# Transposing the expert weights on TensorE instead of VectorE in a macaron block

## The diff under test

The transposition of `comb` moves from VectorE (one instruction a row, in blocks of 32x32, which leaves a row in four groups of 16 partitions) to TensorE (four transposes a row into PSUM, `pe_transpose_comb`), and ScalarE copies the result to SBUF (`act_copy_ct`). `c_rows` then holds a row as 16 partitions of 512 tokens, so that it is stored by one DMA instead of four; `comb` loses its padding from 16 to 32 columns and its memset; the first spread is one 512-column matmul an expert instead of four of 128 columns, one block later. `bc_rows` of the state-space stage shares the memory of `c_rows`, with waits for that. The copy of a pair's rows comes at steps 31 and 33 of its schedule (24 and 26 for rows 2 and 3 of the first pass), where the VectorE transposes came at step 28 (20).

```diff
--- before.py
+++ after.py
@@ -14,7 +14,6 @@
 D = 128
 BATCH, SEQ = 8, 512
 TT = SEQ // P
-Q = 32
 E, NSH = 16, 2
 NE = E + NSH
 BLOCKS = BATCH * NE
@@ -98,8 +97,7 @@
             pass
         act_lo = sb("act_lo", [P, LAG, SEQ], F32R)
         out_t = sb("out_t", [P, SEQ])
-        c_rows = sb("c_rows", [P, 2, P])
-        bc_rows = sb("bc_rows", [4 * NS, SEQ])
+        c_rows = sb("c_rows", [4 * NS, 2, SEQ])
         c_ring = sb("c_ring", [P, C_SLOTS, SEQ])
         c_dram = nc.dram_tensor("c_dram", (2, BATCH, E, SEQ), FP32, kind="Internal").ap()
         c2_dram = nc.dram_tensor("c2_dram", (BATCH, NS, SEQ), FP32, kind="Internal").ap()
@@ -120,7 +118,7 @@
         tie_at = sb("tie_at", [P, 2 * TT, E])
         picked = sb("picked", [P, 2 * TT, E])
         total = sb("total", [P, 2 * TT])
-        comb = sb("comb", [P, 2 * TT, Q])
+        comb = sb("comb", [P, 2 * TT, E])
 
         w_in_sb = sb("w_in_sb", [P, 2, P])
         w_tap = sb("w_tap", [P, 2, TAPS, P])
@@ -257,10 +255,10 @@
 HEAD_POOL = (102, 127, 129)
 HEAD_ACT = (105, 106, 109, 113, 117, 120, 124, 125, 128, 131, 132, 133, 135, 137)
 HEAD_PE = (108, 111, 112, 115, 116, 119, 122, 123, 127, 130, 133, 134)
-FRONT_DVE = {41: 1, 43: 1, 45: 1, 54: 2, 55: 2, 56: 2, 57: 2, 58: 2, 59: 1, 60: 1, 61: 1, 62: 1}
+FRONT_DVE = {41: 1, 43: 1, 45: 1, 54: 2, 55: 2, 56: 2, 57: 2, 58: 2, 59: 1, 60: 1, 61: 1}
 FRONT_POOL = (44, 58)
-FRONT_ACT = (46, 48, 50, 52, 54, 56)
-FRONT_PE = (49, 51, 52)
+FRONT_ACT = (46, 48, 50, 52, 54, 56, 62)
+FRONT_PE = (49, 51, 52, 61)
 
 
 class Setup:
@@ -495,16 +492,15 @@
 
 
 
-Prep = namedtuple("Prep", "apply turn copy logits scores route")
-SLOW = Prep((6, 7), (8, 10), (9, 11), 13, 14, {15 + n: 1 for n in range(14)})
-QUICK = Prep((5, 6), (7, 9), (8, 10), 12, 13, {14 + n: 2 for n in range(7)})
+Prep = namedtuple("Prep", "apply turn copy logits scores route comb_turn comb_copy")
+SLOW = Prep((6, 7), (8, 10), (9, 11), 13, 14, {15 + n: 1 for n in range(13)}, (30, 32), (31, 33))
+QUICK = Prep((5, 6), (7, 9), (8, 10), 12, 13, {14 + n: 2 for n in range(7)}, (23, 25), (24, 26))
 
 
 class Ffn:
 
 
     FIRST_STEPS, ROUTE_STEPS = 27, 25
-    STORED = 16 * P // Q
     PAIRED = {2: 9, 4: 37, 6: 73}, {2: 1, 4: 37, 6: 73}
 
     def __init__(self, nc, ctx, m, p, setup, norm, c_dram, out):
@@ -527,7 +523,8 @@
         self.xt_copied, self.logits_ready, self.tanh_ready, self.score_ready = (
             sem("xt_copied"), sem("logits_ready"), sem("tanh_ready"), sem("score_ready"))
         self.x_hi_ready, self.x_lo_ready = sem("x_hi_ready"), sem("x_lo_ready")
-        self.comb_ready, self.ct_turned, self.ct_stored = sem("comb_ready"), sem("ct_turned"), sem("ct_stored")
+        self.comb_ready, self.ct_ready, self.ct_copied, self.ct_stored = (
+            sem("comb_ready"), sem("ct_ready"), sem("ct_copied"), sem("ct_stored"))
         self.c_loaded = [sem(f"c_loaded{n}") for n in range(C_SLOTS)]
         self.route_step = sem("route_step")
         self.stored = sem("stored") if out is not None else None
@@ -563,17 +560,14 @@
     def load_weights_of_rows(self, sp):
         m = self.m
         rows = None if self.out is None else self.out.rearrange("b (t p) d -> b p t d", p=P)
-        c_parts = self.c_dram.rearrange("b e (t q k) -> b q e t k", t=TT, k=Q)
 
         def store_row(r):
-            sp.wait_ge(self.ct_turned, r + 1)
-            for q in range(P // Q):
-                sp.dma_start(c_parts[r, q], m["c_rows"][q * Q:q * Q + E, r % 2].rearrange("e (t k) -> e t k", t=TT)
-                             ).then_inc(self.ct_stored, 16)
+            sp.wait_ge(self.ct_copied, r + 1)
+            sp.dma_start(self.c_dram[r], m["c_rows"][0:E, r % 2, :]).then_inc(self.ct_stored, 16)
 
         store_row(0)
         for r in range(BATCH):
-            sp.wait_ge(self.ct_stored, self.STORED * (r + 1))
+            sp.wait_ge(self.ct_stored, 16 * (r + 1))
             for e in range(2 if self.p == 0 and r == 0 else 0, E):
                 if self.mamba and r == 0 and e < C_SLOTS:
                     sp.wait_ge(self.mamba.mul_done, ALL_PAIRS - RING + e // 2 + 1)
@@ -653,6 +647,12 @@
         nc.scalar.activation(self.route_score(r, rows).rearrange("p t e -> p (t e)"), flat(m["th"]), ACT.Copy, scale=0.5, bias=0.5
                              ).then_inc(self.score_ready, 1)
 
+    def act_copy_ct(self, ae, r):
+        nc, m = self.nc, self.m
+        ae.wait_ge(self.ct_ready, r + 1)
+        need(ae, self.ct_stored, 16 * (r - 1))
+        nc.scalar.activation(m["c_rows"][0:E, r % 2], self.misc[0:E, :], ACT.Copy).then_inc(self.ct_copied, 1)
+
     def act_read_acc(self, ae, i):
         ae.wait_ge(self.down_done, (i + 1) * NE)
         need(ae, self.ot_ready, i)
@@ -682,6 +682,10 @@
         self.act_scores(ae, 0, 2)
         yield
         self.act_high_x(ae, 0)
+        yield
+        ae.wait_ge(self.mamba.c_stored, 16 * BATCH)
+        ae.wait_ge(self.mamba.parts_ready, BATCH)
+        self.act_copy_ct(ae, 0)
         yield
 
     def act_blocks(self, ae):
@@ -706,6 +710,8 @@
                         ae.wait_ge(self.comb_ready, 1)
                     nc.scalar.activation(self.s_bank[:, g % 2], self.h_bank[:, g % 2], ACT.Silu
                                          ).then_inc(self.sg_ready, 1)
+                if self.p == 0 and g == 2:
+                    self.act_copy_ct(ae, 0)
                 for j in ([g - 2] if g > 1 else []) + ([g - 1, g] if g == BLOCKS - 1 else []):
                     ae.wait_ge(self.act_ready, j + 1)
                     need(ae, self.down_done, j - LAG + 1)
@@ -719,6 +725,8 @@
                     self.act_copy_xt(ae, 1)
                 if self.p == 0 and g == 5:
                     self.act_scores(ae, 1, 1)
+                if g == (1 if self.p else 15):
+                    self.act_copy_ct(ae, 1)
                 r, step = self.step_of(g)
                 at = self.steps_of(r)
                 if step in at.apply:
@@ -727,6 +735,8 @@
                     self.act_copy_xt(ae, r + at.copy.index(step))
                 if step == at.scores:
                     self.act_scores(ae, r, 2)
+                if step in at.comb_copy:
+                    self.act_copy_ct(ae, r + at.comb_copy.index(step))
                 if k == 6 and i + 1 < BATCH:
                     self.act_high_x(ae, i + 1)
                 yield
@@ -746,7 +756,7 @@
             m[n][:, 0:nt * m[n].shape[1] // (2 * TT)] for n in (
                 "biased pair_sum g_score g_ge g_gt masked top8 above tied n_above tie_at picked total").split())
         g_rank, g_in = m["g_rank"][:, 0:nt * GROUPS], m["g_in"][:, 0:nt * GROUPS]
-        score, comb = self.route_score(r, rows), m["comb"][:, tiles, 0:E]
+        score, comb = self.route_score(r, rows), m["comb"][:, tiles]
         if r == 0:
             part = lambda n: self.scratch[:, n * nt * E:(n + 1) * nt * E].rearrange("p (t e) -> p t e", t=nt)
             rest = lambda n: self.scratch[:, 3 * nt * E:3 * nt * E + nt * n]
@@ -836,15 +846,10 @@
         s.settle()
         s.do(nc.vector.reciprocal(total, total_too))
         s.settle()
+        need(dve, self.ct_ready, r + rows - 2)
         nc.vector.scalar_tensor_tensor(comb, weighted, ROUTE_SCALE, total.unsqueeze(2).broadcast_to([P, nt, E]),
                                        ALU.mult, ALU.mult).then_inc(self.comb_ready, 1)
         assert s.n == (self.ROUTE_STEPS if r else self.FIRST_STEPS), s.n
-        yield
-        dve.wait_ge(self.comb_ready, b + 1)
-        for n in range(r, r + rows):
-            need(dve, self.ct_stored, self.STORED * (n - 1))
-            nc.vector.transpose(m["c_rows"][:, n % 2], m["comb"][:, TT * (n % 2):TT * (n % 2 + 1)].rearrange(
-                "p t e -> p (t e)")).then_inc(self.ct_turned, 1)
         yield
 
     def dve_front(self, dve):
@@ -909,7 +914,7 @@
                     self.dve_add(dve, i - 1, self.misc)
                 if self.p == 0 and 6 <= g < 14:
                     next(routing, None)
-                    if g < 11:
+                    if g < 10:
                         next(routing, None)
                 if g == 9 and self.p == 0:
                     self.setup.wait_row(dve, 2)
@@ -949,17 +954,22 @@
                                     m["router_sb"][:, :], start=True, stop=True)
         last.then_inc(self.logits_ready, 1)
 
+    def pe_transpose_comb(self, pe, r):
+        nc, m = self.nc, self.m
+        self.onto_misc(pe, self.ct_copied, r + 1)
+        pe.wait_ge(self.comb_ready, self.rows_before(r) + 1)
+        for t in range(TT):
+            last = nc.tensor.transpose(self.misc[0:E, t * P:(t + 1) * P], m["comb"][:, TT * (r % 2) + t, :],
+                                       m["ident"][:, :])
+        last.then_inc(self.ct_ready, 1)
+
     def pe_spread_first(self, pe):
 
         self.onto_misc(pe, self.w_done, 1)
-        pe.wait_ge(self.ct_turned, 1)
+        pe.wait_ge(self.ct_copied, 1)
         for e, dst in enumerate((self.misc, self.acc)):
-            for q in range(P // Q):
```

(20 more changed lines are left out.)

## What the kernel has to compute

```python
# x: [8, 512, 128]; ffn = 16 routed experts + 2 shared, F = 128; attn = selective scan (Mamba), 16 states
x = x + 0.5 * ffn(layernorm(x))
x = x + attn(layernorm(x))
x = x + 0.5 * ffn(layernorm(x))

def ffn(x):                                   # x: [T, 128]
    scores = sigmoid(x @ router_w.T)          # [T, 16]
    s = scores + bias
    # best 2 of 4 groups (sum of the two best in each), then the 4 best experts in them
    topk_idx = top_k(where(group_mask, s, -1), 4)
    tw = scores[topk_idx]; tw = tw / (tw.sum() + 1e-20) * 2.5
    combine = sum(one_hot(topk_idx, 16) * tw) # [T, 16], zero where not chosen
    y = (silu(x @ gate_w[e]) * (x @ up_w[e])) @ down_w[e]      # every expert, every token
    return sum_e(y[e] * combine[:, e]) + shared_experts(x)
```

## Baseline

| | |
|---|---|
| time, median of 3 runs | 953.36 us (949.53 to 954.88) |
| profiled execution, its time | 949.53 us |
| its span | 947.8 us |
| TensorE matmuls busy | 891.9 us (94%) |
| VectorE busy | 732.0 us (77%) |
| ScalarE busy | 574.7 us (61%) |
| GpSimd busy | 644.2 us (68%) |
| Silu of a block on ScalarE (L707), 128x512 | 582 ns each |
| VectorE transposes of `comb` (L846) | 16 of 302 ns (median) |
| stores of `c_rows` (L571) | 64 of 8 KB, 2.3 us from issue to landing |
| ring loads of the experts (L581) | 254 of 256 KB, 3.2 us from issue to landing |

### Its profile

The page is one execution under the profiler, slowest core; times in us unless marked ns, Lnnn a source line. Parts: engine busy times, 40 slices in busy tenths (PEclk is TensorE's granted clock), DMA queues, the critical chain, the costliest instruction groups (busy, mean ns, idle before and its releaser), DMA issues. The chain is left out here.

```text
span 947.8 us, 11910 instructions
## 1 busy us (share of the span) xinstructions
PE 891.9 (94%) x3571; PEld 637.3 (67%) x3571; DVE 732.0 (77%) x1240; ACT 574.7 (61%) x1022; POOL 644.2 (68%) x469
## 2 busy tenths in 40 slices
PE   5799999999999999899999978889999999999997
PEld 4677788788867766444445434358878878878885
DVE  5577777876874568999999999966877787696664
ACT  5555475565564677889777785226557556555554
POOL 5466665666664466999999988646667567566665
PEclk9899999999999999999999998899999999999999
DMA  9522333243332223344433443233334234334430
GB/s 246 175 84 89 110 112 89 74 151 112 90 108 85 77 79 103 112 157 155 144 133 128 157 140 127 89 128 118 112 106 131 93 97 150 100 101 135 134 111 13
DMA packets 66608, 110.29 MB, mean 116 GB/s; under 512 B 12264, under 2 KB 24688, under 8 KB 66544
## 3 DMA queue, kind: packets, MB, share of 16 engines
q1 hardware_dynamic: 66544, 109.54, 36.5%
HBM read 106.63 MB, written 2.88 MB: 116 GB/s over the span
## 5 line engine op out<-in xcount | busy, mean ns | idle before, releaser
L622 POOL TENSOR_TENSOR act_lo<-act,act_hi 128x512 fp32r<-128x512 f32 x288 | 375.4, 1305 | 255.2 <-ACT act_hi L714 254.7
L707 ACT ACTIVATE bank<-bank 128x512 f32<-128x512 f32 x254 | 147.7, 582 | 249.5 <-PE bank L998 236.6
L899 DVE TENSOR_TENSOR sg<-bank,c_ring 128x512 f32<-128x512 f32 x254 | 174.1, 686 | 119.3 <-ACT bank L707 109.8
L994 PE MATMUL bank<-x_parts,w_hi 128*128 128x512 f32 x576 | 239.8, 416 | 16.2 <-DVE act L905 12.9
L905 DVE TENSOR_TENSOR act<-sg,bank 128x512 f32<-128x512 f32 x288 | 198.1, 688 | 59.7 <-PE bank L998 30.2
L998 PE MATMUL bank<-x_parts,w_hi 128*128 128x512 f32 x576 | 229.1, 398 | 0.0
L995 PE MATMUL bank<-x_parts,w_lo 128*128 128x512 f32 x576 | 229.0, 398 | 0.0
L714 ACT ACTIVATE act_hi<-act 128x512 fp32r<-128x512 f32 x288 | 179.4, 624 | 1.6 <-DVE act L905 1.0
L994 PEld LDWEIGHTS bank<-x_parts,w_hi 128*128 128x128 f32 x576 | 109.6, 190 | 52.3 <-DVE act L905 22.4
L998 PEld LDWEIGHTS bank<-x_parts,w_hi 128*128 128x128 f32 x576 | 109.5, 190 | 25.9
L995 PEld LDWEIGHTS bank<-x_parts,w_lo 128*128 128x128 f32 x576 | 109.8, 191 | 25.0 <-issue 2.6
(11 more groups left out here) (172 smaller groups left out, 1030.9 us busy)
## 6 DMA issues: line engine op xcount, KB each, us to landing
c_ring<-c_dram SPq DMA_DIRECT2D x254, 256.0 KB, 3.2
c_ring<-c_dram SPq DMA_DIRECT2D x64, 512.0 KB, 3.7
out<-x_sb SPq DMA_DIRECT2D x8, 256.0 KB, 2.7
stage<-in_L_ffn_gate_w SPq DMA_DIRECT2D x4, 256.0 KB, 5.0
stage<-in_L_ffn_up_w SPq DMA_DIRECT2D x4, 256.0 KB, 5.1
stage<-in_L_ffn_down_w SPq DMA_DIRECT2D x4, 256.0 KB, 5.3
c_dram<-c_rows SPq DMA_DIRECT2D x64, 8.0 KB, 2.3
x_sb<-in_L_attn_hidden_states SPq DMA_DIRECT2D x2, 256.0 KB, 3.1
```

The costliest lines, as they stand in the source:

```text
L622: self.nc.gpsimd.tensor_tensor(m["act_lo"][:, g % LAG], m["act"][:, g % ACTS], m["act_hi"][:, g % LAG].bitcast(FP32), ALU.subtract).then_i ...
L707: nc.scalar.activation(self.s_bank[:, g % 2], self.h_bank[:, g % 2], ACT.Silu).then_inc(self.sg_ready, 1)
L899: nc.vector.tensor_tensor(m["sg"][:, g % 2], silu, weight, ALU.mult).then_inc(self.w_done, 1)
L994: nc.tensor.matmul(dst, m["w_hi"][:, k, n, :], x_hi, start=True, stop=False)
```

## A guess before measuring

TensorE was taken to bound both expert passes, VectorE the state-space stage. From 953.4 us, plus 7.7 for transposes, minus 1.8 at the start and 0.5 at the state-space end, gave 958.8, stated as 958.5 us; range 952.5 to 963.5 us.

## On the chip

Change in run time: +0.64%.

The kernel with the change takes 959.83 us (median of 5 runs, 956.42 to 960.45) against 953.36 us: a ratio of 1.0064, with a 95% interval of 1.0037 to 1.0093. It is slower by 0.64%. (The ratio is estimated from the single runs; the quotient of the two medians is 1.0068.)

A forecast was written before the change was run, and what follows sets the result against it.

The forecast's parts named there:

- forecast of slower: Whole kernel: slower by over 0.5%, chance 0.53; within 0.5%, 0.40; faster by over 0.5%, 0.07.
- VectorE's relief is worth nothing in the passes: Both mixture-of-experts passes: TensorE sets the pace, so taking sixteen transposes from VectorE frees nothing there.
- The size of a row and their number: Expert passes: four TensorE transposes charged at 0.55 us a row, 14 of sixteen rows on the path, 7.7 us more.
- The copy on ScalarE is free: One ScalarE copy of about 0.6 us a row goes to an engine with room, about 56% busy in the passes.
- The end of the state-space stage: Before the last scan, for which TensorE waits, two VectorE transposes of 0.49 us disappear: 0.5 us saved.
- The gain at the start: Row 0, kernel start: one store instead of four should be down about 1.8 us sooner, ahead of the ring loads.
- The strongest case against: TensorE stalls absorb transposes or rows cost under 0.3 us, and start returns over 3 us: about 950 us; no separate chance.

## Afterwards

### Why the forecast of slower held, and which of its steps did not

**The main cause.** The change made the kernel slower, 959.83 us against 953.36, because TensorE, which is busy nearly all the time in both passes of the experts, was given four transposes a row, and these cost 0.43 us a row there. With one transpose in place of four in thirteen of the sixteen rows (the weights of most tokens are then left out) the kernel took 956.15 us, a ratio of 1.0021 instead of 1.0064. Blocks are timed here by the start of their Silu on ScalarE. Between block 18 and block 143 of the second pass, where six rows are turned, it took 271.22 us instead of 273.14 us, and 270.44 and 270.74 us in two traces of the kernel before. Six times 0.43 is 2.6 us, and that is what this stretch lost (2.4 to 2.7 us). Rows 2 to 7 of the first pass lost 2.15 us by their steps. With 0.44 us for that pass's second row the transposes cost 5.2 us in all, an estimate from these steps.

**VectorE's relief is worth nothing in the passes: right but for a trifle.** Sixteen transposes of 0.3 us left VectorE. In the second pass, where TensorE is listed as busy throughout, each pair of rows moved the later blocks by 0.87 to 0.90 us. In the first pass the pairs of rows 2 and 3 and of rows 4 and 5 moved them by 0.65 us only. For rows 2 and 3 the trace of before shows a reason: right behind its two transposes VectorE's product comes late and TensorE's next matmuls start 0.36 and 0.34 us apart instead of 0.23, which is 0.24 us that the changed kernel does not have there. (That these two transposes caused this wait is read off the order of the instructions, not shown by a run; for rows 4 and 5 the wait that shrank lies ahead of the transposes.)

```profile
103.09 0.51 DVE L846 STREAM_TRANSPOSE c_rows<-comb 128x128 f32<-128x128 f32 x2
104.64 0.40 PE L998 MATMUL bank<-x_parts,w_hi 128*128 128x512 f32 x1
105.00 0.19 PEld L994 LDWEIGHTS bank<-x_parts,w_hi 128*128 128x128 f32 x1 [0.41 <-DVE act L905]
105.00 0.50 PE L994 MATMUL bank<-x_parts,w_hi 128*128 128x512 f32 x1
105.34 0.40 PE L995 MATMUL bank<-x_parts,w_lo 128*128 128x512 f32 x1
```

**The size of a row and their number: too large.** 0.55 us a row for 14 rows, 7.7 us, was charged after the 0.60 us in which the timeline lists four other transposes. In the listing neighbouring matmuls overlap, so the last one's modelled tail was counted. What counts is how much later the matmuls behind start, which is 0.36 us for the next one and 0.44 us from the second on. One of the 14 rows, the second of the second pass, cost nothing: it is turned while TensorE waits at the boundary of the passes, and leaving three of its transposes out changed nothing there (50.63 us from the last scan to block 18, against 50.56 us). So 5.2 us stand against 7.7. The Trainium skill (TensorE: Matmul & The Clock Gate, Part 4: PE-mode transpose) states about 275 ns for a 128x128 bf16 transpose inside a kernel. The listed duration here, fp32 with 16 columns, is near it (272 ns), but four of them in a row moved the stream by 0.43 us and not by 4 x 0.27.

**The copy on ScalarE is free: right.** With each of twelve rows copied twice the kernel took 958.73 us, ratio 1.0046 (1.0028 to 1.0064), no slower than with one copy. Its trace has a single step of 0.56 us in the passes, at the last pair of rows of the first one.

**The end of the state-space stage: this step failed.** A gain of 0.5 us was forecast, because VectorE has no transposes there to make before its last scan. Only the last distance between two scans became shorter, by 0.24 us (3.49 instead of 3.73 us). What was overlooked is that TensorE has its own program order: its transposes stand at pair 61, the routing result comes 2.36 us after TensorE is ready for them, and the spread and the sums of states behind them are held up. The first Silu of the second pass came 3.69 us after the start of the last scan instead of 0.88 us. With these transposes two pairs later, and nothing else changed, it was 1.55 us and the kernel took 957.12 us, ratio 1.0029 (1.0016 to 1.0042). How much of it reaches the end is less sharp: up to block 18 of the second pass it is 50.56 us after the change against 49.68 us in the trace of before that has the same granted clock there (0.79 in 8 us), and 48.02 us in one in which the clock did not fall; so 0.9 us by the traces with like clocks and about 2.5 us where the clock differs as well. The changed kernel with the later place says the same: 48.05 us where the clock did not fall, and, with one transpose in place of four besides, 49.62 us where it did. That the wait makes the clock fall was not shown: it fell at that place in all four traces of kernels with the wait, and in two of four without it.

**The gain at the start: right in kind, too small, and partly used up.** One store in place of four was to bring the ring loads 1.8 us earlier; VectorE's first multiplication with a ring slot came 2.8 us earlier (31.27 against 34.06 us), and 1.4 to 2.5 us earlier in the four other traces with one store. With four stores put back for that row it came at 33.36 us, and the delay was still there at block 18 (2.84 us later; at least 2.2 us behind any of the traces with one store). Row 1 of the first pass is turned between, and TensorE waits 0.6 us for its routing there, so that the lead over the second trace of before was 1.6 us at block 18 and gone at block 36 (0.5 us behind). From block 18 to 36 two rows are turned (0.65 us) and the granted clock was 0.79 from 90 to 98 us, where before it was 1.00. Between blocks 26 and 30, where no row is turned, the changed kernel lost 1.1 us on the second trace of before. This fall was seen in five of six changed kernels and neither of the two traces of before, and its cause stays open. The sixth is the kernel with one transpose in place of four, so a part of what its trace gained in the first pass is this clock. The same stretch after the change, and then in the second trace of before:

```profile
90.00:98.00 8.00, 5.56 (x18) 4.37 (x18) 7.56 (x23) 2.33 (x4) 3.75 (x5) 0.79 0.22 77
```

```profile
90.00:98.00 8.00, 5.55 (x23) 3.91 (x22) 7.55 (x21) 2.34 (x4) 5.19 (x6) 1.00 0.25 77
```

**The sum.** The forecast was 7.7 - 1.8 - 0.5 = 5.4 us more, 958.8 us, stated as 958.5 us; 6.5 us were measured. That the number came so near is in part luck, because the errors offset one another: 2.5 us too much for the transposes, a gain of 0.5 us that turned into a loss of 0.9 to 2.5 us at the boundary, and a start that gave 1 us more than thought and lost it again, to a wait of 0.6 us and to 1.1 us at the place of the clock fall, which the sum did not have. With one transpose in place of four and the later place together the kernel took 954.19 us, ratio 1.0004 (0.9991 to 1.0018), so taking these two causes away brings back the time of before, to between 0.9 us less and 1.7 us more. The strongest case against, that TensorE's idle gaps would take up the transposes, failed, since in the second pass each of six rows moved every later block by 0.43 to 0.45 us; only the row at the boundary was taken up so.

### What to carry to other kernels

An instruction moved from an engine with room to the one that is never idle costs its spacing in that engine's stream each time (here 0.43 us for four), and what it saves elsewhere is worth something only where the other engine paces; read the spacing as the shift of the starts behind it, not from the listed duration. When work moves into another engine's stream, look at when its input is ready and what stands behind it in that stream: a wait there holds up everything behind it, and a place some steps later can be free. Before two traces are set against each other, take a second trace of one of them; here 4.0 of 8.9 us were also found between two traces of one and the same kernel.

### What the runs showed of the hardware

Small VectorE operations on SBUF operands took about 1.1 us more when they started just after a GpSimd subtraction of 1.3 us: 1.34 and 1.44 us in place of 0.28, ending with it or about 0.15 us behind. Not every kind was held up: a TENSOR_REDUCE that started 0.17 us after such a subtraction took its usual 0.22 us, and a MAX8 that started 0.07 us after one its usual 0.16 us, while TENSOR_TENSOR, SCALAR_TENSOR_TENSOR and TENSOR_SCALAR operations waited. VectorE's 128x512 multiplications, which read one operand from PSUM, show no such stretch: 254 of them lie between 650 and 693 ns, although GpSimd is busy two thirds of the time. The Trainium skill (SBUF — State Buffer, SBUF: two separate sides) says that VectorE and GpSimd share one pair of SBUF ports as an exclusive lock, taken by a VectorE operation with two SBUF inputs (against a GpSimd operation that reads SBUF) or in a two-port mode, and that the loser is fully blocked; the traces agree for the operations with two SBUF inputs. That the TENSOR_SCALAR operations with one SBUF input (0.17 us alone, 1.14 to 1.17 us here) were in a two-port mode is not shown by them.

ScalarE's copy of 16 partitions by 512 elements took 572 ns, as much as one of 64 partitions by 512 (580 ns). One store of 32 KB in lines of 2 KB landed 1.7 us after its issue (median), one of 8 KB in short lines 2.3 us.

Where the granted clock fell to 0.79 in 8 us behind the last scan, the stretch from that scan to block 18 was longer by 1.66 us in the unchanged kernel (49.68 against 48.02 us) and by 1.57 us in the two kernels with the later place (49.62 against 48.05 us).
